# Constants packed side by side on the host and fetched by one transfer behind x

## The edit

The host lays the 13 constants that begin in the first phases side by side in one array of 128 rows by 313 words (identity and ones as pairs of bf16 in a word, the ones on all 128 rows instead of one). One transfer brings it, behind x(0). The tiles become slices of one buffer. The other three of the sixteen (the bias selector and the two halves of the initial slots) follow it on a semaphore of their own, `ld_rows`, which TensorE waits for before the first hidden-state product of the slot update and VectorE before the new slots.

```diff
 SEMS = (
-    ["ld_const", "ld_w1t", "ld_w1s", "ld_w2", "ld_s0", "ld_bias"]
+    ["ld_const", "ld_rows", "ld_w1t", "ld_w1s", "ld_w2", "ld_s0", "ld_bias"]
@@ sync_program
     load_x(0)
-    for dst, src in t.consts:
-        sy.dma_start(out=dst, in_=src).then_inc(sem["ld_const"], 16)
+    sy.dma_start(out=t.cpack, in_=t.i_cpack).then_inc(sem["ld_const"], 16)
+    sy.dma_start(out=t.bias_s, in_=t.i_sel).then_inc(sem["ld_rows"], 16)
+    sy.dma_start(out=t.s0_h[0:64, :], in_=t.i_slot[:, 0:512]).then_inc(sem["ld_rows"], 16)
+    sy.dma_start(out=t.s0_h[64:128, :], in_=t.i_slot[:, 512:1024]).then_inc(sem["ld_rows"], 16)
     for p in range(1, 4):
@@ tensor_program (vector_program and scalar_program alike)
-    pe.wait_ge(sem["ld_const"], 16 * len(t.consts))
+    pe.wait_ge(sem["ld_const"], 16)
@@ slot_hidden
         if gate == 0:
             pe.wait_ge(sem["ld_bias"], 16 * 5)
+            pe.wait_ge(sem["ld_rows"], 16 * 3)
@@ st_snew
         ve.wait_ge(sem["se_n"], 1)
+        ve.wait_ge(sem["ld_rows"], 16 * 3)
@@ build_nc
-    cols = new("cols", [128, 160], F32)
+    cols = new("cols", [128, 384], F32)
+    t.cpack = cols[:, 0:CPACK]
...
+    t.ident = col("ident", 64).bitcast(BF16)
+    t.ones_r = col("ones_r", 64, 1).bitcast(BF16)
+    t.pair_m = col("pair_m", 128)
     t.bpw = col("bpw", 8)
...
-    t.consts = [
-        (t.ident, i_ident), (t.ones_r, i_ones), (t.pair_m, i_pair), (t.bias_s, i_sel),
-        (t.tau_b, i_tau), (t.bpw, i_bp0), (t.bpk2, i_bpk), (t.bu_c, i_bu), (t.b1_c, i_b1),
-        (t.bq_c, i_bq), (t.bk_c, i_bk), (t.lng_c, i_lng), (t.lnb_c, i_lnb), (t.bvp_c, i_bvp),
-        (t.s0_h[0:64, :], t.i_slot[:, 0:512]), (t.s0_h[64:128, :], t.i_slot[:, 512:1024]),
-    ]
@@ make_in_maps
+    words = [np.eye(128, dtype=ml_dtypes.bfloat16).view(np.float32),
+             np.ones((128, 128), dtype=ml_dtypes.bfloat16).view(np.float32),
+             np.tile(np.eye(64, dtype=np.float32), (2, 2)),
+             cpk(bp[0:1024], 8), cpk(bp[1024:2048], 8), cpk(f32("L0_attn_bu"), 8),
...
+    cpack = np.ascontiguousarray(np.concatenate(words, axis=1))
```

More of the change, by code:

```diff
@@ L50 @@
 BIAS_ROWS = 18
+CPACK = 64 + 64 + 128 + 57
 BIAS_OFF = [sum(w for _, w in BIAS_SEL[:i]) for i in range(len(BIAS_SEL) + 1)]
 SEMS = (
-    ["ld_const", "ld_w1t", "ld_w1s", "ld_w2", "ld_s0", "ld_bias"]
+    ["ld_const", "ld_rows", "ld_w1t", "ld_w1s", "ld_w2", "ld_s0", "ld_bias"]
     + [f"ld_wp{j}" for j in range(ND)]
@@ L547, in vector_program @@
     ve.wait_ge(sem["se_tau"], 1)
-    ve.wait_ge(sem["ld_const"], 16 * len(t.consts))
+    ve.wait_ge(sem["ld_const"], 16)
     ve.tensor_scalar(t.invc, t.invc, 0.1, None, ALU.add)
@@ L812, in scalar_program @@
     _load_tab(se, TAB_SIG)
-    se.wait_ge(sem["ld_const"], 16 * len(t.consts))
+    se.wait_ge(sem["ld_const"], 16)
     se.activation(t.invc, t.tau_b, AF.Abs).then_inc(sem["se_tau"], 1)
@@ L1013, in build_nc @@
     t.i_wp_pk = din("wp_pk", [128, ND * 3072])
-    i_bp0 = din("bp0_pk", [128, 8])
-    i_bpk = din("bpk_pk", [128, 8])
-    i_bu = din("bu_pk", [128, 8])
     t.i_Wo_pk = din("Wo_pk", [128, 8 * 1024])
@@ L1021, in build_nc @@
     t.i_w1t_pk = din("w1t_pk", [128, 8 * 512])
-    i_b1 = din("b1_pk", [128, 4])
     t.i_w2_pk = din("w2_pk", [128, 4 * 64])
     t.i_b2 = din("b2", [64])
-    i_tau = din("tau_b", [128, 1])
     t.i_Wih_pk = din("Wih_pk", [128, 6 * 8 * 512])
@@ L1030, in build_nc @@
     t.i_wq_pk = din("wq_pk", [128, 8 * 256])
-    i_bq = din("bq_pk", [128, 2])
     t.i_wk_pk = din("wk_pk", [128, 8 * 256])
-    i_bk = din("bk_pk", [128, 2])
     t.i_wv_pk = din("wv_pk", [128, 8 * 1024])
     t.i_bv = din("bv", [1024])
-    i_lng = din("lng_pk", [128, 8])
-    i_lnb = din("lnb_pk", [128, 8])
     t.i_wvp_pk = din("wvp_pk", [128, 8 * 1024])
-    i_bvp = din("bvp_pk", [128, 8])
     t.i_wo2_pk = din("wo2_pk", [128, 8 * 1024])
     t.i_bof = din("bof", [1024])
[L1042 to L1045, removed]
+    t.i_cpack = din("cpack", [128, CPACK])
+    t.i_sel = din("bias_sel", [BIAS_ROWS, BIAS_OFF[-1]], BF16)
     t.o_out = nc.dram_tensor("out", [T, 1024], F32, kind="ExternalOutput").ap()
@@ L1117, in build_nc @@
     t.w2 = new("w2", [128, 4, 64], BF16)[:]
-    t.ident = new("ident", [128, 128], BF16)[:]
-    t.pair_m = new("pair_m", [128, 128], F32)[:]
     t.bias_s = new("bias_s", [BIAS_ROWS, BIAS_OFF[-1]], BF16)[:]
     t.bias_t = new("bias_t", [BIAS_ROWS, 512], BF16)[:]
-    t.ones_r = new("ones_r", [1, 128], BF16)[:]
     t.b2_r = new("b2_r", [1, 64], BF16)[:]
@@ L1142, in build_nc @@
     t.b1_c = col("b1_c", 4)
-    t.bias_h = col("bias_h", 4)
     t.bq_c = col("bq_c", 2)
@@ L1149, in build_nc @@
     t.tau_b = col("tau_b", 1)
+    assert used[0] == CPACK
+    t.bias_h = col("bias_h", 4)
     t.invc = col("invc", 1)
@@ L1235, in make_in_maps @@
             sel[r, BIAS_OFF[n]:BIAS_OFF[n] + w] = 1
-    pair = np.tile(np.eye(64, dtype=np.float32), (2, 2))
+    words = [np.eye(128, dtype=ml_dtypes.bfloat16).view(np.float32),
+             np.ones((128, 128), dtype=ml_dtypes.bfloat16).view(np.float32),
+             np.tile(np.eye(64, dtype=np.float32), (2, 2)),
+             cpk(bp[0:1024], 8), cpk(bp[1024:2048], 8), cpk(f32("L0_attn_bu"), 8),
+             cpk(f32("L0_ffn_b1"), 4), cpk(f32("L0_ffn_bq"), 2), cpk(f32("L0_ffn_bk"), 2),
+             cpk(f32("L0_ffn_ln_g"), 8), cpk(f32("L0_ffn_ln_b"), 8), cpk(f32("L0_ffn_bvp"), 8),
+             np.broadcast_to(f32("L0_ffn_tau").reshape(1, 1), (128, 1))]
+    cpack = np.ascontiguousarray(np.concatenate(words, axis=1))
     common = {
-        "wp_pk": wp_pk, "bp0_pk": cpk(bp[0:1024], 8), "bpk_pk": cpk(bp[1024:2048], 8),
-        "bu_pk": cpk(f32("L0_attn_bu"), 8), "Wo_pk": pk(f32("L0_attn_Wo"), 8),
+        "wp_pk": wp_pk, "cpack": cpack, "Wo_pk": pk(f32("L0_attn_Wo"), 8),
         "bo": f32("L0_attn_bo"), "slot_init": f32("L0_ffn_slot_init"),
         "w1s_pk": pk(f32("L0_ffn_w1")[1024:2048], 8),
-        "w1t_pk": pk(f32("L0_ffn_w1")[0:1024], 8), "b1_pk": cpk(f32("L0_ffn_b1"), 4),
+        "w1t_pk": pk(f32("L0_ffn_w1")[0:1024], 8),
         "w2_pk": pk(f32("L0_ffn_w2"), 4), "b2": f32("L0_ffn_b2"),
-        "tau_b": np.ascontiguousarray(
-            np.broadcast_to(f32("L0_ffn_tau").reshape(1, 1), (128, 1))),
         "Wih_pk": jtpk(np.ascontiguousarray(f32("L0_ffn_Wih").T)),
@@ L1248, in make_in_maps @@
         "bih": f32("L0_ffn_bih"), "bhh": f32("L0_ffn_bhh"),
-        "wq_pk": pk(f32("L0_ffn_wq"), 8), "bq_pk": cpk(f32("L0_ffn_bq"), 2),
-        "wk_pk": pk(f32("L0_ffn_wk"), 8), "bk_pk": cpk(f32("L0_ffn_bk"), 2),
+        "wq_pk": pk(f32("L0_ffn_wq"), 8), "wk_pk": pk(f32("L0_ffn_wk"), 8),
         "wv_pk": pk(f32("L0_ffn_wv"), 8), "bv": f32("L0_ffn_bv"),
-        "lng_pk": cpk(f32("L0_ffn_ln_g"), 8), "lnb_pk": cpk(f32("L0_ffn_ln_b"), 8),
-        "wvp_pk": pk(f32("L0_ffn_wvp"), 8), "bvp_pk": cpk(f32("L0_ffn_bvp"), 8),
+        "wvp_pk": pk(f32("L0_ffn_wvp"), 8),
         "wo2_pk": pk(f32("L0_ffn_wo"), 8), "bof": f32("L0_ffn_bo"),
-        "ident": np.eye(128, dtype=ml_dtypes.bfloat16),
-        "ones_r": np.ones((1, 128), dtype=ml_dtypes.bfloat16),
-        "pair_m": pair, "bias_sel": sel,
+        "bias_sel": sel,
     }
```

## The computation

```python
xn = layernorm(x)                                   # x: 8 x 8192 x 1024, f32
# branch 1: a gated recurrence over time
w, k, u = xn @ Wp[:, :1024] + bp0, xn @ Wp[:, 1024:2048] + bpk, xn @ Wu + bu
gate = sigmoid(w)
s = gate * (s * tanh(k) + u) + (1 - gate) * s       # step by step over the 8192 rows
y1 = s_all @ Wo + bo
# branch 2: 64 memory slots
h = gelu(concat(xn, mean(slot_init)) @ w1 + b1)
alpha = softmax over the top 8 of ((h @ w2 + b2) / (abs(tau) + 0.1))
slot_input = alpha.T @ xn                           # then GRU update, slot attention, layernorm
y2 = (alpha @ slot_values) @ wo + bo2
out = x + y1 + y2
```

## The kernel as it stood

| what | value |
|---|---|
| time, median of 3 | 1246.38 us (1245.48 to 1246.93) |
| the profiled execution: time / span of the slowest core | 1246.18 us / 1244.1 us |
| spans of cores 0 to 7 | 1244.1, 1234.0, 1232.5, 1236.7, 1237.1, 1242.5, 1244.0, 1238.7 us |
| granted TensorE clock, mean of each core | 0.979 to 0.983 |
| TensorE busy, core 0 | 1127.0 us (91%) |
| TensorE busy, core 0, 0 to 47.2 us / 150 to 230 us | 0.00 us / 79.24 us |

### Profiler output for the unedited kernel

How to read it: one execution, slowest core, us unless ns; L and a number is a source line. 1 busy time by engine, 2 the same in 40 slices (tenths; PEclk the granted TensorE clock), 3 DMA queues, 4 the chain that set the end, 5 groups by cost and what they waited for, 6 DMA issues and landing times.

```text
span 1244.1 us, 16859 instructions; the slowest of 8 cores (1232.5 to 1244.1 us)
## 1 busy us (share of the span) xinstructions
PE 1127.0 (91%) x6021; PEld 519.8 (42%) x6021; DVE 632.0 (51%) x1087; ACT 487.7 (39%) x807; POOL 21.6 (2%) x41
## 2 busy tenths in 40 slices
PE   0036699999999999999999999999999999999998
PEld 0023344444444444444444444444444444444443
DVE  0113556657484665748566574755655723333333
ACT  0334573645647374555736456473423300000000
POOL 1110000000000000000000000000000000000000
PEclk9976899999999999999999999999999999999999
DMA  9991102016021202612021120204669199999996
GB/s 177 155 194 68 68 1 102 35 68 170 1 102 34 102 27 76 126 78 102 1 103 37 67 102 1 102 1 102 97 120 201 51 316 334 326 325 328 323 343 246
DMA packets 38975, 162.16 MB, mean 130 GB/s; under 512 B 4809, under 2 KB 7277, under 8 KB 33005
## 3 DMA queue, kind: packets, MB, share of 16 engines
q1 hardware_dynamic: 23357, 96.90, 23.5%
q0 software_dynamic: 6320, 30.63, 14.5%
q10 hardware_dynamic: 9216, 33.56, 6.7%
HBM read 143.46 MB, written 48.23 MB: 154 GB/s over the span
## 4 chain that ended last, share of the span: by engine, by line
PE 63%; DVEq 10%; DVE 8%; ACT 5%; issue 5%; DMA 4%; SPq 2%; ACTq 2%
PE ps L294 30%; PE ps L514 18%; PE ps L272 8%; DVEq L624 5%; ACT sb_dump L822 3%; SPq L90 2%; DMA sb_x_sl<-x 2%; DVE sb_xn_tm L581 2%; ACTq L821 2%; PE ps L257 2%; DVEq L618 2%; PE ps L521 1%; DVE sb_a_sb L625 1%; DVEq L605 1%; DVEq L579 1%
## 5 line engine op out<-in xcount | busy, mean ns | idle before, releaser
L294 PE MATMUL ps<-sb_xn_f,sb_wp 128*128 128x512 bf16 x3072 | 687.3, 380 | 0.0
L294 PEld LDWEIGHTS ps<-sb_xn_f,sb_wp 128*128 128x128 bf16 x3072 | 297.3, 98 | 350.0 <-issue 5.8
L619 DVE SCALAR_TENSOR_TENSOR sb_a_sb<-sb_g_sb,sb_s_sb 128x512 f32<-128x512 f32 x128 | 88.6, 692 | 249.0 <-ACT sb_s_sb L881 243.4
L878 ACT ACTIVATE sb_g_sb<-ps,sb_cols 128x512 f32<-128x512 f32 x128 | 87.6, 684 | 214.3 <-PE ps L294 213.9
L802 DVE TENSOR_TENSOR sb_xo<-ps,sb_xo 128x1024 f32<-128x1024 f32 x64 | 75.3, 1218 | 169.0 <-PE ps L521 169.0
L629 DVE TENSOR_TENSOR_SCAN sb_ys<-sb_a_sb,sb_ys,sb_b_sb 128x512 bf16<-128x512 f32 x120 | 154.0, 1284 | 8.9
L881 ACT ACTIVATE sb_s_sb<-ps,sb_cols 128x512 f32<-128x512 f32 x128 | 87.5, 684 | 114.1 <-PE ps L294 114.0
L514 PE MATMUL ps<-sb_Wo,sb_yo 128*128 128x512 bf16 x576 | 127.4, 379 | 0.0
L272 PE MATMUL ps<-sb_xn_f,sb_w1t 128*128 128x512 bf16 x512 | 121.8, 383 | 2.0 <-DVE sb_xn_f L588 2.0
L622 DVE SCALAR_TENSOR_TENSOR sb_b_sb<-ps,sb_cols,sb_g_sb 128x512 f32<-128x512 f32 x128 | 95.6, 747 | 39.8 <-PE ps L294 39.7
L514 PE MATMUL ps<-sb_Wo,sb_ys 128*128 128x512 bf16 x448 | 99.3, 379 | 0.0
(11 more groups left out here) (153 smaller groups left out, 389.5 us busy)
## 6 DMA issues: line engine op xcount, KB each, us to landing
sb_x_sl<-x SPq DMA_DIRECT2D x32, 1024.0 KB, 6.9
sb_xo<-x SPq DMA_DIRECT2D x32, 1024.0 KB, 36.4
out<-sb_xo ACTq DMA_DIRECT2D x64, 512.0 KB, 10.7
ys_out<-sb_ys SPq DMA_DIRECT2D x14, 1024.0 KB, 3.9
sb_yo<-ys_out SPq DMA_DIRECT2D x9, 1024.0 KB, 41.8
sb_wp<-wp_pk POOLq DMA_DIRECT2D x8, 768.0 KB, 10.8
sb_cw<-Whh_pk POOLq DMA_DIRECT2D x6, 1024.0 KB, 15.8
sb_ys<-ys_out SPq DMA_DIRECT2D x5, 1024.0 KB, 39.2
```

Source lines behind the costliest of these rows:

```text
L294: mm = pe.matmul(W[w_bank(g)], t.wp[:, j].rearrange("p (c k m) -> p c k m", c=3, k=ND)[:, c, k], t.xn_f[:, ph % 3, k, :], start=(k == 0), ...
L619: ve.scalar_tensor_tensor(t.a_sb, t.g_sb[:, j % 2, :], -2.0, t.s2_sb[:, j % 2, :], ALU.mult, ALU.mult)
L878: se.activation(t.g_sb[:, j % 2, :], W[w_bank(g)], AF.Sigmoid, bias=t.bpw[:, j:j + 1]).then_inc(sem["se_g"], 1)
```

## Timing with the edit

The edit saved 1.8% of the run time.

The changed kernel takes 1224.07 us (median of 4 runs, 1222.60 to 1225.72) where the kernel before, run beside it, takes 1246.66 us: a ratio of 0.9819, interval 0.9801 to 0.9837, or 22.6 us less. In the profiled execution (1222.60 us) core 2 is the slowest with a span of 1220.4 us; the spans of the eight cores lie between 1216.9 and 1220.4 us, where they lay between 1232.5 and 1244.1 us.

What follows compares the result with a forecast made beforehand. The prediction took the first phase, until about 62 us, to be bounded by the wait for all sixteen constants. A wait shorter by 27 us, less 3 us given back, made 24 us: 1222 us forecast, range 1208 to 1235.

Steps and rivals of the forecast that it cites:

- The first stretch is bounded by the wait for constants: Until about 62 us: ScalarE, TensorE and VectorE each wait for all sixteen constants, the last landing at 47.1 us.
- The wait shrinks by some 27 us, from 47.1 to about 20: Kernel start: packed constants land at 16 to 24 us, so the first wait shortens by some 27 us.
- The step behind the 20 us: Kernel start: traffic falling to about 160 GB/s from 12.8 us is inferred to show the first x transfer ending there.
- The third x meets the weights and gives back about 3 us: Third x load, formerly over idle engines: it meets the rest of the weights; 3 us is subtracted from the gain.
- The sum, 27 less 3 is 24 us: Whole kernel: 27 us from the shorter first wait, less 3 us given back, leaves a gain of 24 us.
- Faster, with a chance of 0.95: Whole kernel time: chance 0.95 of faster, 0.03 of the same, 0.02 of slower.
- The second x takes 29.6 us again, beside the weights: Second x load, while weight transfers fill the DMA engines: if it again takes 29.6 us, it lands near 65 us.
- The rival, that x and weights only slow each other: Early DMA stretch: second tile lands at 92 us as before, time stays at 1246 us; chance of same 0.03.

## Looking back

### Why the prediction was right

The main cause: in the kernel before, all three compute engines waited at their start until the last constants had come at 47.1 us (40.8 to 51.6 us over the cores, mean 45.3); with the constants in one transfer of 1252-byte rows they start at 22.0 to 24.9 us (mean 23.2), and the kernel is 22.6 us shorter (1224.07 against 1246.66 us, ratio 0.9819). When the changed kernel was held back until a gate weight had landed at 46.4 to 49.6 us, the whole gain was gone: ratio 1.0016 (1.0000 to 1.0033). So it is the earlier start that shortens the time; anything else in the change is worth less than about 3 us, by which that start lay behind the 45.3 us.

Point by point:

- *The first stretch is bounded by the wait for constants.* Right. The eight cores of the kernel before already showed it side by side: the cores that started at 40.8, 41.6 and 44.0 us had spans of 1232.5, 1234.0 and 1236.7 us, those that started at 47.2, 48.7 and 51.6 us had 1244.1, 1242.5 and 1244.0 us. A difference of starts between cores, at equal work, is a rough experiment that the trace makes for nothing. It is rough because the core that started at 51.6 us ended with the one that started at 47.2: its second x took 24.4 instead of 29.6 us.
- *The wait shrinks by some 27 us, from 47.1 to about 20.* The mechanism was right and the size 2 us too large: on the slowest core the constants came at 22.3 us, 24.8 us earlier. The step behind the 20 us was right only in part. The traffic falls from 245 to 160 GB/s at 12.8 us, and this was read as the end of the first x. By then SyncE's queue had moved 1.99 MB, and x is 2.10 MB; but from 12.8 to 22 us GpSimd's queue took 91.8% of the DMA engines' time (39.1% from 4.2 to 12.8 us), and the rest of x crept in beside it until 17.0 us. In the changed kernel x landed at 15.4 us, and the packed constants 6.9 us behind it.
- *The third x meets the weights and gives back about 3 us.* Wrong in place, and in size by 1 to 2 us. On the slowest core the third x gave back nothing: its statistics started at 98.63 us without waiting for a transfer. Of the 24.8 us won at the start 23.7 reached the end. Over all cores the start moved by 22.1 us and the span by 19.9 us on the mean (both worked out from the eight cores' rows and spans). The 2 us lost on the way match the second x, whose later half took 29.0 instead of 26.9 us on the mean; for the third x ScalarE waited on one core only, 1.1 us. The slowest core gained more than the mean because the starts now lie within 2.9 us of each other instead of 10.8. The third x does collide with the weights a little further on: with the constants fetched ahead of x, the second x landed another 6.4 us earlier, the third was then waited for until 101.0 us, and 4 of the 6.4 us were lost.
- *The sum, 27 less 3 is 24 us.* The 23.7 us of the slowest core's span and the 22.6 us of the time come close to it partly by luck: the start was put 2 us too high and the loss 2 us too high (1.1 us on the slowest core), and the two errors cancel.
- *Faster, with a chance of 0.95.* The time fell clear of the noise. If "faster" is held to a bar of 2%, the 1.8% measured counts as the same, and the forecast itself (1222 against 1246.38 us) stayed just under the bar; then 0.95 was too much.
- *The second x takes 29.6 us again, beside the weights.* Right on the slowest core: 30.3 us. The weights were not new to it: GpSimd's queue took 75.6% of the engines' time beside it before and 78.4% after. The rival, that x and weights only slow each other so that the second x lands at 92 us as before, is refuted by its landing at 68.3 us.
- *What makes the constants late* the prediction left open: the number of transfers, the three late ones in the wait, or the small rows. Taking only the three late transfers out of the wait gave 5.0 us (ratio 0.996, 0.9936 to 0.9984). Packing alone, with those three still waited for, gave 0.984 (0.9814 to 0.9866). And one single transfer of the same constants, cut into ten pieces of 128 bytes a row, ended the first wait at 37.4 us on the mean of the cores and gave only 0.9911 (0.9882 to 0.9941). So it is the number of small packets, not the number of transfers, that made most of the delay: 1152 packets more (1280 less 128) cost 14.2 us (37.4 less 23.2), where the thirteen separate transfers cost 18.4 us (41.6 less 23.2); what makes the other 4.2 us stays open. Shared out over 16 DMA engines 1152 are 72 packets each, an estimate of 0.2 us for one on the average.

Why is a small piece so slow? In the run with ten pieces a row the queue of the weights and the queue of the constants advanced packet for packet from 13 to 23 us, 221 and 220 packets, though a packet of the weights held 7.1 KB on the mean and a piece 128 bytes. The pieces took 4.0% of the engines' time and the weights 97.2%: shared out over 16 engines, a piece got through every 0.7 us and was itself in transfer for 0.03 us (both worked out from these rows). So it waited for its turn behind the weights. When the packets of the weights were smaller, 2.0 KB on the mean from 23 to 26 us, a piece got through every 0.2 us. No run took the weights away altogether.

That small pieces are slow agrees in direction with the Trainium skill, "DMA: Bandwidth & Descriptors", section "Specifications", which puts the smallest transfer for full rate at 512 bytes; the rows of the thirteen constants had 4 to 512 bytes before, and a row of the packed array has 1252. The same page, "Queues, rings and completion order", says that each DMA engine takes turns between its queues and drains one whole packet, typically some 9 to 17 descriptors, before it switches. The equal counts agree with taking turns; how many pieces go in one turn the trace doesn't show.

### What to carry to other kernels

Look at what the first instruction of each engine waits for, and at the packets under 512 bytes in the queue that carries it: here thirteen constants of 125 KB together, in pieces of 4 to 512 bytes, held the start until 41.6 us on the mean of the cores even without the three late transfers, while the 2 MB of x ahead of them had landed by 17.6 us in the same run. Lay such constants side by side so that each partition gets one long row, and wait at the start only for what is used there. Where cores do equal work but start at different times, their spans tell beforehand roughly how much of an earlier start reaches the end.

### What the runs showed of the hardware

- Two queues that both had work advanced packet for packet, however unequal the packets: from 13 to 23 us 221 packets of the weights (7.1 KB each on the mean) and 220 of SyncE's queue, nearly all pieces of 128 bytes; in the kernel before 200 and 194 in the same stretch.
- A queue of small packets holds up the issuing engine too: behind 1280 pieces of 128 bytes the next issue on SyncE took 19.19 us instead of 0.48.
- The same packed transfer, issued at 1.06 us ahead of x, lets ScalarE start at 3.5 to 4.4 us on the eight cores; issued at 2.06 us behind 2 MB of x, only at 22.0 to 24.9 us.
- The two halves of the first x, 1 MB each and issued half a microsecond apart, land far apart once the weights load beside them: at 7.8 and 17.0 us on core 0 of the kernel before, near 9 and near 20 us with the constants ahead of x.
